# Attention by long convolution and routed experts on one core: zero fills, table steps, the q turn and late fetches in other places, and weight offsets read one tile at a time

## Chip, cores and metric

One core of a Trainium2 chip. The metric is the device time of one execution in microseconds; less is better.

## What is computed

The context is the key and the value of an attention that is a causal convolution; the normed input is its query. Then a layer of eight low-rank experts follows, of which each row takes two. Cut to what matters (H = 32 heads of 8 rows, B = 16, L = 512, rows of 512 numbers):

```python
kv = einsum('bhil,bhjl->bijhl', k_, v_)
y = irfft(rfft(kv, 2 * L) * rfft(ssm_kernel, 2 * L))[..., :L]
out = einsum('bijhl,bhil->bjhl', y + kv * D, layernorm(x))
x = x + out
n = layernorm(x)
routing_weights = softmax(n / norm(n) @ router_w)
rw, selected_experts = top_k(routing_weights, 2)
combine = rw / sum(rw), spread over the 8 experts
x = x + sum over e of combine[:, e] * (n @ Wa[e] @ Wb[e])
```

## The kernel before

All is float32. A head is one block of 128 rows by 512. The program runs in slots s = 0 to 48; slot s does the convolution of head s in eight units (`convolve(s, 0)` to `(s, 7)`, line 645, unit u with u//2 + 1 matmuls into one of three PSUM banks), which VectorE multiplies by sums of q (`weigh`, line 825) and adds up in two halves (`sum_pairs`, line 843). Beside it stand, for the next heads, the turn of c (`turn_c`, line 625), its products (`own_products`, line 802), the turn of q (`turn_q`, line 635) with ScalarE's copies out (`q_out`, line 478) and the sums of q (`q_sums`, line 816); for the head before, the turn back of the new x (`turn_x2`, line 659), ScalarE's copy of it (`keep_x2`, line 517) and the router's logits (`logits`, line 672). c, q and x2 are turned through one PSUM bank, `t_ps`; logits, ranks and the ends of the expert regions share another, `m_ps`.

Every four heads a quad is routed: `route` (line 871, 14 small VectorE steps), `ranks` on TensorE (line 685), `slots` (line 908), and GpSimd scatters the normed rows of the quad into regions by expert, in DRAM (`scatter`, line 435). The heads lie in four windows of 8, 8, 12 and 4 heads. When a window's last quad has its slots, VectorE makes a table in 17 steps (`make_table`, line 939): where each region ends, which rows and which expert each tile of 128 rows has, and where each row's outputs will lie (`out_of`). The first 12 steps (`TAB`) are what SyncE and TensorE read; the last 5 give `out_of`. SyncE then opens the window (`open_window`, line 319): it reads the ends, fills 128 rows with zeros behind each of the eight regions, waits for all scatters and fills, and loads the first rows. The window's tiles run in the next slots in positions: A turns the rows of one tile and the hidden block of another (`turn_rows`, `turn_hidden`), B makes the outputs of one tile and the hidden block of the next (`outputs`, `hidden`). There are 23, 23, 31 and 15 tiles, 92 in all; windows open in slots 11, 19, 31 and 35. A slot has 6 positions, 4 in slots 19 to 30, and 8 from slot 32 on, where no convolution is left. `PLAN` says which tile stands where. An expert's weights are picked by an offset that TensorE reads from the table into its registers, eight tiles at once, in `turn_rows` (line 700).

When all tiles of a window are stored, GpSimd fetches each head's two output rows per row into one of two buffers (`fetch`, line 443; `GATHER` gives the slot), VectorE adds them with their shares (`combine`, line 983), SyncE stores the head. From head 2 on a fetch waits until the head two before it is added.

Each engine has one queue in the order of its code: TensorE's order is in the loop from line 763, VectorE's from line 1007, ScalarE's from line 590, SyncE's (all plain DMAs) from line 381, GpSimd's (all indirect DMAs) from line 461.

```python
if i == 0 and q:
    pe.wait_ge(s_slot, q)
    if window_of_head(h) != window_of_head(h - 1):
        pe.wait_ge(s_tab, YTAB * window_of_head(h))
```

These lines of `logits` let the first logits of a window wait for all 17 steps of the table before (`YTAB`).

## Time and profile before

| | us |
|---|---|
| median of 3 runs | 827.38 (824.91 to 830.96) |
| profiled execution | 821.24 |
| its span, first to last instruction | 819.4 |
| TensorE busy | 675.2 (82%) |
| VectorE busy | 528.4 (64%) |
| ScalarE busy | 356.0 (43%) |
| GpSimd busy | 195.3 (24%) |
| moved by DMA | 151.15 MB, mean 184 GB/s |

PE is TensorE's matmuls, PEld its weight loads, DVE VectorE, ACT ScalarE, POOL GpSimd, SP SyncE; a q behind a name is the engine's sequencer. A wait reads: engine, line, and what released it. The granted clock is a share of TensorE's full clock.

### The profile page before, as it was taken

The page shows a single profiled execution, that of the slowest core. Times are in us where ns is not written, and L with a number is a line of the kernel's source. Part 1 is how long each engine was busy: PE and PEld are TensorE (multiplying, and loading weights), DVE is VectorE, ACT ScalarE, POOL GpSimd, SP SyncE. Part 2 cuts the span into 40 slices and gives each one's busy share as a digit, 9 for nine tenths or more (in the row PEclk, how much of TensorE's full clock was granted, in tenths as well). Part 3 has the DMA queues.
Part 4 walks back from the last instruction along what each step waited for, and adds up shares of the span by engine and source line. Part 5 has one row for each costly group of instructions (what it writes and reads, how often), then busy time and mean ns, then how long its engine had stood idle before and what let it go on. Part 6 is the DMA issues. An engine that isn't in the chain of part 4 may idle for free.

```text
span 819.4 us, 11826 instructions
## 1 busy us (share of the span) xinstructions
PE 675.2 (82%) x3524; PEld 524.3 (64%) x3524; DVE 528.4 (64%) x1048; ACT 356.0 (43%) x953; POOL 195.3 (24%) x200
## 2 busy tenths in 40 slices
PE   4898789776999999693999998999787994899930
PEld 3666677665877877572778777787565663566620
DVE  2888989976786778762788987888673333000333
ACT  4454345333454555350455644354233552455520
POOL 0000061050005000400108404630502054002443
PEclk9999999989999999896999999999897999799985
DMA  8674352337356444536547744663454489666896
GB/s 257 186 212 133 106 198 70 113 132 213 123 155 233 155 163 149 196 109 201 144 144 243 235 156 164 232 193 117 154 154 137 143 280 319 231 204 218 289 324 194
DMA packets 103389, 151.15 MB, mean 184 GB/s; under 512 B 9440, under 2 KB 49888, under 8 KB 103328
## 3 DMA queue, kind: packets, MB, share of 16 engines
q1 hardware_dynamic: 93088, 116.83, 44.7%
q0 software_dynamic: 10240, 33.56, 12.1%
q8 instruction: 31, 0.51, 0.3%
q14 instruction: 30, 0.25, 0.1%
HBM read 90.77 MB, written 59.59 MB: 184 GB/s over the span
## 4 chain that ended last, share of the span: by engine, by line
PE 58%; DVE 15%; DMA 11%; issue 6%; SPq 4%; ACT 2%; POOL 2%; POOLq 0%; DVEq 0%; ACTq 0%
PE y L655 28%; PE h_ps L724 8%; PE o_ps L739 7%; DMA got<-outputs,out_of 6%; PE xg_ps L713 4%; PE t_ps L631 3%; PE m_ps L681 3%; SPq L324 3%; DVE weighted L854 2%; DVE weighted L851 2%; DMA sorted_rows<-zeros 2%; DVE x L988 2%; PE t_ps L641 2%; DVE qs L820 2%; PE t_ps L668 1%
## 5 line engine op out<-in xcount | busy, mean ns | idle before, releaser
L655 PE MATMUL y<-pair,toep 128*128 128x320 f32 (+1 forms) x1280 | 341.4, 416 | 16.7 <-DVE weighted L840 15.3
L655 PEld LDWEIGHTS y<-pair,toep 128*128 128x128 f32 x1280 | 240.1, 195 | 78.1 <-issue 22.8
L724 PEld LDWEIGHTS h_ps<-wa,xg_turned 128*128 128x128 f32 x736 | 96.0, 198 | 61.2 <-issue 61.1
L988 DVE SCALAR_TENSOR_TENSOR x<-got,share,x 128x512 f32<-128x512 f32 x64 | 48.0, 751 | 118.9 <-DMA got<-outputs,out_of 117.8
L724 PE MATMUL h_ps<-wa,xg_turned 128*128 x736 | 104.7, 287 | 6.0 <-ACT hidden_turned L561 5.7
L840 DVE TENSOR_TENSOR weighted<-y,qs 128x320 f32<-128x320 f32 x128 | 62.5, 488 | 72.7 <-PE y L655 71.4
L415 POOL TENSOR_TENSOR rstd<-ve,minus_half 128x2 f32<-128x2 f32 (+3 forms) x25 | 20.0, 800 | 370.4 <-DVE ve L800 370.4
L453 POOL DMA_INDIRECT got<-outputs,out_of x64 | 75.9, 1185 | 117.4 <-DMA outputs<-yo 63.2
L739 PE MATMUL o_ps<-wb,hidden_turned 128*128 x184 | 101.4, 634 | 0.9 <-ACT yo L567 0.9
L713 PE MATMUL xg_ps<-cst,xg 128*128 128x128 f32 x368 | 59.8, 288 | 48.5 <-DMA xg<-sorted_rows 38.5
L440 POOL DMA_INDIRECT sorted_rows<-xn,slot_of x64 | 80.4, 1256 | 36.5 <-DVE slot_of L919 19.4
L549 ACT COPY xg_turned<-xg_ps 128x512 f32<-128x512 f32 x92 | 53.4, 581 | 74.6 <-PE xg_ps L713 74.4
L489 ACT COPY weighted<-weighted 128x288 f32<-128x288 f32 x64 | 27.1, 424 | 133.9 <-DVE weighted L840 133.9
L713 PEld LDWEIGHTS xg_ps<-cst,xg 128*128 128x128 f32 x368 | 46.4, 152 | 54.4 <-DMA xg<-sorted_rows 40.1
L567 ACT COPY yo<-o_ps 128x512 f32<-128x512 f32 x92 | 54.1, 588 | 51.7 <-PE o_ps L739 50.5
L820 DVE TENSOR_TENSOR qs<-qs 128x1536 f32<-128x1536 f32 x32 | 56.3, 1759 | 31.2 <-ACT qs L484 31.2
L837 DVE TENSOR_TENSOR weighted<-y,qs 128x256 f32<-128x256 f32 x128 | 53.6, 419 | 25.9 <-PE y L655 25.1
L854 DVE TENSOR_TENSOR weighted<-weighted 128x768 f32<-128x768 f32 x64 | 61.3, 958 | 6.1 <-DMA weighted<-in_x_turned_dram 3.9
L851 DVE TENSOR_TENSOR weighted<-weighted 128x768 f32<-128x768 f32 x64 | 60.7, 949 | 0.8 <-ACT weighted L490 0.8
L813 DVE TENSOR_TENSOR pair<-c_in 128x1536 f32<-128x1536 f32 x32 | 56.0, 1750 | 0.1
L520 ACT ACTIVATE x<-t_ps 128x512 f32<-128x512 f32 x32 | 19.1, 597 | 84.3 <-PE t_ps L668 84.3
L631 PEld LDWEIGHTS t_ps<-cst,c_row 128*128 128x128 f32 x256 | 39.5, 222 | 16.8 <-issue 12.9
(100 smaller groups left out, 722.1 us busy)
## 6 DMA issues: line engine op xcount, KB each, us to landing
xg<-sorted_rows SPq DMA_DIRECT2D x92, 256.0 KB, 3.9
outputs<-yo SPq DMA_DIRECT2D x92, 256.0 KB, 3.1
c_in<-in_c_t_dram SPq DMA_DIRECT2D x32, 352.0 KB, 4.8
sorted_rows<-zeros SPq DMA_DIRECT2D x39, 256.0 KB
x<-in_x_t_dram SPq DMA_DIRECT2D x32, 256.0 KB, 5.0
c_row<-in_c_flat_dram SPq DMA_DIRECT2D x32, 256.0 KB, 3.7
toep<-padded_taps SPq DMA_DIRECT2D x32, 256.0 KB, 4.2
weighted<-in_x_turned_dram SPq DMA_DIRECT2D x32, 256.0 KB, 3.3
```

Of the source, the lines that this page charges most:

```text
L440: nc.gpsimd.indirect_dma_start(sorted_x, bass.IndirectOffsetOnAxis(slot_of[:, k, h:h + 1], 0), xn[:, h % XR, :], None).then_inc(s_sc[h % X ...
L453: nc.gpsimd.indirect_dma_start(got[:, h % GR, k, :], None, outputs_of[win], bass.IndirectOffsetOnAxis(out_of[:, k, h:h + 1], 0)).then_inc( ...
L631: turned = pe.matmul(t_ps[:, n * P:(n + 1) * P], c_row[:, n * P:(n + 1) * P], less_sum, start=(n == 0), stop=(n == NB - 1), skip_group_che ...
L655: product = pe.matmul(y_ps[no % YB][:, 0:hi - lo], toep[:, h % 2, (r - n) * P:(r - n + 1) * P], pair[:, h % 2, n, lo:hi], start=(n == 0), ...
L713: turned = pe.matmul(xg_ps[:, n * P:(n + 1) * P], xg[:, t % TR, n * P:(n + 1) * P], ident, start=(n == 0), stop=(n == NB - 1), is_transpos ...
L724: product = pe.matmul(h_ps[:, 0:RANK], xgt[:, n * P:(n + 1) * P], wa_flat[:, bass.ds(offsets[t] + n * RANK, RANK)], start=(n == 0), stop=( ...
L739: pe.matmul(o_ps[:], hidt[:, t % 2, :], wb_flat[:, bass.ds(offsets[t], L)], start=True, stop=True).then_inc(s_o, 1)
L820: nc.vector.tensor_tensor(q[:, :, 0:D0].rearrange("p n (d c) -> p n d c", d=3), repeated(own), shifted(own, B), ALU.add)\
L840: nc.vector.tensor_tensor(wt[:, r, 2 * STRIP + TAIL:W4 + CH // 2], y[:, 0:REC - 2 * CH], q[:, 2 * CH:REC], ALU.mult)\
L851: nc.vector.tensor_tensor(rolled, own, rolled, ALU.add).then_inc(s_sum, 1)
L854: nc.vector.tensor_tensor(rest, rest, rolled, ALU.add).then_inc(s_sum, 1)
L988: added = nc.vector.scalar_tensor_tensor(x[:, h, :], got[:, h % GR, k, :], share[:, k, h:h + 1], x[:, h, :], ALU.mult, ALU.add)
```

## The change

Zero fills: `clear_rows` issues them in the slot before the window opens, two in each of its first four positions, each pair ahead of that position's tile loads and stores; `open_window` keeps only the waits. The weights of the experts are loaded in slots 3 to 6 instead of 0 to 3; heads are stored a slot later.

Table steps: the ends are copied out of `m_ps` at once (`keep_ends`), and only that copy is waited for by the next logits; the table's other steps are two functions, `make_table` behind `weigh(s, 5)` and `find_outputs` behind `weigh(s, 6)`. Likewise `route` is `first_choice` (5 steps) and `second_choice` (9).

q turn: `turn_q` moves ahead of the third expert position and of `turn_x2`; `turn_x2` moves behind `convolve(s, 4)`, and units 4 to 7 stand one expert position later. The waits on `t_ps` change with it, and so does ScalarE's order.

Weight offsets: `weights_of(t)` reads one entry, between `outputs` and `hidden`.

Late fetches: eight more buffers lie in `pair` and `qs`, which no convolution needs by then; heads from 9 on use them, and from slot 33 on up to four heads are fetched in a slot.

```diff
-TAB, YTAB = 12, 17
+TAB, YTAB = 13, 18
...
-        while j < H and len(some) < (1 if s < H else 2) and done_slot(window_of_head(j)) < s:
+        while j < H and len(some) < (1 if s <= H else 4) and done_slot(window_of_head(j)) < s:
...
+def buffer_of(h):
+    return h % GR if h < EARLY else GR + (h - EARLY) % MORE
...
+            def clear_rows(win, e):
+                if e == 0:
+                    sp.wait_ge(s_tab, YTAB * win + TAB)
+                    ends[win] = loaded(mybir.EngineType.SP, table[0:1, win % 2, 0:E], ROWS - P)
+                sp.dma_start(sorted_x[bass.ds(ends[win][e], P), :].rearrange("p (n c) -> p n c", n=NB), no_row).then_inc(s_zero, 16)
...
             def weights(s):
-                if s < NB:
+                n = s - 3
+                if 0 <= n < NB:
...
+                    for win in range(NW):
+                        if s == opens(win) - 1 and p < E // 2:
+                            clear_rows(win, 2 * p)
+                            clear_rows(win, 2 * p + 1)
...
-                for h in fetched(s - 1):
+                for h in fetched(s - 2):
                     store(h)
...
-                if h >= GR:
-                    pool.wait_ge(s_fin, h - GR + 1)
+                i = buffer_of(h)
+                if h == EARLY:
+                    pool.wait_ge(s_wt, NU * H)
+                if uses_of(h) > 1:
+                    pool.wait_ge(s_fin, max(j for j in range(h) if buffer_of(j) == i) + 1)
...
-                        pe.wait_ge(s_tab, YTAB * window_of_head(h))
+                        pe.wait_ge(s_tab, YTAB * (window_of_head(h) - 1) + 1)
...
+            def weights_of(t):
+                win = window_of_tile(t)
+                if t == TFIRST[win]:
+                    pe.wait_ge(s_tab, YTAB * win + TAB)
+                offsets[t], = loaded(mybir.EngineType.PE, chunk_of(1, win, t - TFIRST[win], 1), (E - 1) * L)
...
                     if a is not None:
                         outputs(a)
                     if b is not None:
+                        weights_of(b)
                         hidden(b)
...
+                if following:
+                    turn_q(s + 1)
+                experts(s, 2)
+                if this:
+                    convolve(s, 4)
                 if back:
                     turn_x2(s - 1)
                     logits(s - 1)
-                experts(s, 2)
-                if following:
-                    turn_q(s + 1)
                 experts(s, 3)
                 if this:
-                    convolve(s, 4)
+                    convolve(s, 5)
...
                 if this:
                     weigh(s, 5)
+                if choosing:
+                    first_choice((s - 4) // QUAD)
+                if ended is not None:
+                    make_table(ended)
...
+                if this:
+                    weigh(s, 6)
+                if choosing:
+                    second_choice((s - 4) // QUAD)
+                if ended is not None:
+                    find_outputs(ended)
```

What the orders of three engines show. TensorE, one tile near the end of the program (`xg_ps` the turned rows, `o_ps` outputs, `h_ps` hidden), before:

```order
L730 MATMUL h_ps<-cst,hidden 128x128 [waits hidden_evacuated]
L739 REGISTER_ALU [waits outputs_evacuated,hidden_turned_out]
L739 MATMUL o_ps<-wb,hidden_turned 128x512
L724 ISA [waits hidden_turned_out,rows_evacuated]
L724 MATMUL h_ps<-wa,xg_turned 128x128
```

and now:

```order
L751 MATMUL h_ps<-cst,hidden 128x128 [waits hidden_evacuated]
L760 REGISTER_ALU [waits outputs_evacuated,hidden_turned_out]
L760 MATMUL o_ps<-wb,hidden_turned 128x512
L298 TENSOR_LOAD table
L745 ISA [waits hidden_turned_out,rows_evacuated]
L745 MATMUL h_ps<-wa,xg_turned 128x128
```

The read of one offset stands behind the outputs and ahead of the waits of hidden, in each of the 92 tiles; the reads of eight ahead of every eighth tile's turn are gone.

SyncE, slot 18, at whose end window 1 opens (`outputs<-yo` is the store of a tile, `xg<-sorted_rows` the load of one, `weighted` the turned x), before:

```order
L344 DMA outputs<-yo 128x512 [waits outputs_evacuated] x2
L283 TENSOR_LOAD table [waits table_steps]
L324 ISA
L324 DMA sorted_rows<-zeros 512x1x128
...
L283 TENSOR_LOAD table [waits rows_sent3,rows_sent2,zero_rows_written,rows_sent1,rows_sent0]
L339 ISA [waits rows_turned]
L339 DMA xg<-sorted_rows 128x512
```

and now:

```order
L298 TENSOR_LOAD table [waits table_steps]
L339 ISA
L339 DMA sorted_rows<-zeros 512x1x128
...
L332 DMA weighted<-in_x_turned_dram 128x4x128 [waits sum_steps]
...
L361 DMA outputs<-yo 128x512 [waits outputs_evacuated] x2
L298 TENSOR_LOAD table [waits rows_sent3,rows_sent2,zero_rows_written,rows_sent1,rows_sent0]
L356 ISA [waits rows_turned]
L356 DMA xg<-sorted_rows 128x512
```

All eight fills now stand ahead of the slot's last two stores; two stand ahead of the load of the turned x.

VectorE, slot 9, where window 0 gets its table (`slot_of` the slots, `weighted<-y` the weighing, `qs` the sums of q), before:

```order
L919 TENSOR_REDUCE slot_of<-at 128x2x4
L959 CAST table<-m_ps 1x8
...
L981 TENSOR_TENSOR out_of<-of_k,slot_of 128x2x8
L813 TENSOR_TENSOR pair<-c_in 128x4x384
L814 TENSOR_TENSOR pair<-c_in 128x4x64
L820 TENSOR_TENSOR qs<-qs 128x4x384
```

and now:

```order
L960 TENSOR_REDUCE slot_of<-at 128x2x4
L982 COPY ends_sb<-m_ps 128x8
L836 TENSOR_TENSOR pair<-c_in 128x4x384
...
L863 TENSOR_TENSOR weighted<-y2,qs 128x320
L1003 CAST table<-ends_sb 1x8
...
L1017 TENSOR_SCALAR table<-of_k 1x23
L860 TENSOR_TENSOR weighted<-y0,qs 128x2x128
L1034 TENSOR_TENSOR of_e<-of_e 128x8
```

One copy stands where 17 steps stood; the products and sums for the next head come right behind it, and the table's steps come behind the weighing of units 5 and 6.

## Rows read from the trace of the kernel before

**Rows 1.** Waits of all engines: who waited for whom, total us, times, longest.

```profile
DVE x L988 <- DMA got<-outputs,out_of: 117.8, 22, 55.7
...
POOL got L453 <- DVE x L988: 41.4, 17, 6.5
...
PE xg_ps L713 <- DMA xg<-sorted_rows: 38.5, 5, 12.6
...
PE m_ps L681 <- DVE out_of L981: 15.6, 3, 5.5
PE y L655 <- DVE weighted L840: 15.3, 7, 3.9
...
PE xg_ps L713 <- issue: 9.9, 7, 2.0
...
DVE weighted L854 <- DMA weighted<-in_x_turned_dram: 3.9, 1, 3.9
...
PE m_ps L681 <- DVE slot_of L919: 2.4, 4, 0.9
```

**Rows 2.** Busy time by stretch: length, PE, PEld, DVE, ACT, POOL, clock, DMA share, GB/s.

```profile
266.70:285.92 19.22, 19.22 (x111) 15.52 (x110) 13.91 (x25) 10.10 (x30) 1.25 (x3) 1.00 0.49 156
161.00:183.80 22.80, 17.77 (x78) 15.03 (x77) 18.35 (x46) 7.42 (x19) 11.14 (x12) 0.79 0.32 118
...
325.20:355.00 29.80, 23.16 (x122) 18.71 (x121) 18.62 (x46) 11.87 (x33) 11.00 (x12) 0.89 0.47 162
...
516.00:533.00 17.00, 17.00 (x96) 13.64 (x95) 15.15 (x27) 6.77 (x21) 9.73 (x8) 1.00 0.74 244
569.30:596.00 26.70, 21.18 (x107) 17.30 (x106) 19.08 (x46) 9.43 (x26) 12.18 (x11) 0.87 0.44 151
...
645.00:700.50 55.50, 38.65 (x224) 26.32 (x223) 19.80 (x58) 24.54 (x63) 22.14 (x23) 0.93 0.80 264
...
745.40:786.50 41.10, 37.90 (x207) 25.72 (x206) 11.85 (x16) 22.55 (x56) 17.49 (x18) 0.96 0.85 282
786.50:819.40 32.90, 1.04 (x2) 0.21 (x2) 12.21 (x17) 0.58 (x1) 13.47 (x14) 0.58 0.75 247
```

**Rows 3.** TensorE in order of time, the first turn of each window: start, us, idle before.

```profile
202.41 1.12 PE L713 MATMUL xg_ps<-cst,xg 128*128 128x128 f32 x4 [4.86 <-DMA xg<-sorted_rows]
...
384.56 1.11 PE L713 MATMUL xg_ps<-cst,xg 128*128 128x128 f32 x4 [12.58 <-DMA xg<-sorted_rows]
...
618.70 1.12 PE L713 MATMUL xg_ps<-cst,xg 128*128 128x128 f32 x4 [7.91 <-DMA xg<-sorted_rows]
...
700.56 1.11 PE L713 MATMUL xg_ps<-cst,xg 128*128 128x128 f32 x4 [11.54 <-DMA xg<-sorted_rows]
```

**Rows 4.** The chain that ended last, where window 1 opens: start, us, what.

```profile
368.70 1.99 SPq L283
...
380.03 1.68 SPq L283
...
381.87 2.64 DMA xg<-sorted_rows
```

**Rows 5.** Line 283, the reads of the table: ns min/median/max, first and last start.

```profile
L283 SPq TENSOR_LOAD <-table x16: 526/1294/2272, 188.5 to 754.2; - x16
L283 PEldq TENSOR_LOAD <-table x12: 1699/2358/5469, 196.9 to 761.5; - x12
```

**Rows 6.** Order of time in one tile after the last convolution.

```profile
714.12 1.10 PE L739 MATMUL o_ps<-wb,hidden_turned 128*128 x2
...
714.53 0.27 ACT L561 COPY hidden_turned<-h_ps 128x128 f32<-128x128 f32 x1
...
715.06 1.14 PE L724 MATMUL h_ps<-wa,xg_turned 128*128 x8
```

**Rows 7.** GpSimd in order of time: the first fetch of heads 16, 17 and 28.

```profile
749.55 0.94 POOL L453 DMA_INDIRECT got<-outputs,out_of  x1 [56.38 <-DMA outputs<-yo]
...
752.05 0.94 POOL L453 DMA_INDIRECT got<-outputs,out_of  x1 [0.30 <-issue]
...
799.87 0.94 POOL L453 DMA_INDIRECT got<-outputs,out_of  x1 [2.10 <-DVE x L988]
```

More of the change, by code:

```diff
@@ L61 @@
 GR = 2
+MORE = 8
 TR = 3
@@ L147, with uses_of @@
 GATHER = gathers()
-END = max(SLOTS, len(GATHER)) + 1
+END = max(SLOTS, len(GATHER)) + 2
+EARLY = sum(len(some) for some in GATHER[:H + 1])
+def buffer_of(h):
+    return h % GR if h < EARLY else GR + (h - EARLY) % MORE
+def uses_of(h):
+    return len([j for j in range(h + 1) if buffer_of(j) == buffer_of(h)])
 def fetched(s):
@@ L233, in build @@
         yo = sb("yo", [P, TR, L])
-        got = sb("got", [P, GR, 2, L])
+        got = sb("got", [P, GR, 2 * L])
+        spare = [a[:].rearrange("p i n c -> p (i n c)")[:, k * 2 * L:(k + 1) * 2 * L] for a in (pair, qs) for k in range(MORE // 2)]
+        fetched_to = [(got[:, i] if i < GR else spare[i - GR]).rearrange("p (k n) -> p k n", k=2) for i in range(GR + MORE)]
         y_ps = [bank(f"y{i}") for i in range(YB)]
@@ L267, in build @@
         s_yo = [sem(f"outputs_stored{i}") for i in range(TR)]
-        s_g = [sem(f"outputs_fetched{i}") for i in range(GR)]
+        s_g = [sem(f"outputs_fetched{i}") for i in range(GR + MORE)]
         s_got, s_part, s_fin, s_out = sem("slot_parts"), sem("first_share_added"), sem("head_finished"), sem("stored")
@@ L292, in _ @@
         def _(sp):
-            rows = {}
+            rows, ends = {}, {}
             no_row = zeros[:].unsqueeze(1).to_broadcast([P, NB, P])
@@ L317, in load_x_turned @@
                 sp.dma_start(wt[:, :, WX:WREC], x_turned[h]).then_inc(s_xt, 16)
+            def clear_rows(win, e):
[3 more added lines that the diff above has]
+                sp.dma_start(sorted_x[bass.ds(ends[win][e], P), :].rearrange("p (n c) -> p n c", n=NB), no_row).then_inc(s_zero, 16)
             def open_window(win):
-                sp.wait_ge(s_tab, YTAB * win + TAB)
-                ends = loaded(mybir.EngineType.SP, table[0:1, win % 2, 0:E], ROWS - P)
-                for e in range(E):
-                    sp.dma_start(sorted_x[bass.ds(ends[e], P), :].rearrange("p (n c) -> p n c", n=NB), no_row).then_inc(s_zero, 16)
                 for i in range(XR):
@@ L869, in lengths, with wide, masks_of, first_choice @@
                 nc.vector.tensor_scalar(nn2[:, lo:hi], nn2[:, lo:hi], 1e-24, None, ALU.max).then_inc(s_nn, 1)
-            def route(q):
+            def wide(a):
+                return a.unsqueeze(2).to_broadcast([P, QUAD, E])
+            lower = preference.unsqueeze(1).to_broadcast([P, QUAD, E])
+            def masks_of(q):
+                i0 = QUAD * q - FIRST[window_of_head(QUAD * q)]
+                return [masks[:, k, i0:i0 + QUAD, :] for k in range(2)]
+            def first_choice(q):
                 win = window_of_head(QUAD * q)
@@ L874, in route @@
                 done = [0]
-                wide = lambda a: a.unsqueeze(2).to_broadcast([P, QUAD, E])
-                lower = preference.unsqueeze(1).to_broadcast([P, QUAD, E])
-                i0 = QUAD * q - FIRST[win]
-                mask = [masks[:, k, i0:i0 + QUAD, :] for k in range(2)]
+                mask = masks_of(q)
                 def step(ins):
@@ L896, in route, with second_choice, step @@
                 step(nc.vector.tensor_tensor(mask[0], lg[:, 1], wide(red[:, 1]), ALU.is_equal))
+            def second_choice(q):
+                win = window_of_head(QUAD * q)
+                first = STEPS * q + CHOSEN
+                done = [0]
+                mask = masks_of(q)
+                def step(ins):
+                    done[0] += 1
+                    ins.then_inc(s_rt, 1)
+                    dve.wait_ge(s_rt, first + done[0])
                 step(nc.vector.scalar_tensor_tensor(lg[:, 2], mask[0], -HUGE, lg[:, 0], ALU.mult, ALU.add))
@@ L949, in step @@
                     dve.wait_ge(s_tab, first + done[0])
-                dve.wait_ge(s_end, win + 1)
-                ends = m_ps[:, 64:64 + E]
+                ends = ends_sb[:]
                 out = table[0:1, win % 2]
-                count, upto_e, jump, moved = (of_e[:, i] for i in range(4))
+                count, upto_e, jump = (of_e[:, i] for i in range(3))
                 some = full[:, 0:E * n].rearrange("o (e j) -> o e j", j=n)
                 over = passed[0:1, 0:tiles * E].rearrange("o (k e) -> o k e", e=E)
-                chosen = passed[:, 0:2 * n * E].rearrange("p (k i e) -> p k i e", k=2, e=E)
                 ks = cst[0:1, K_K:K_K + tiles]
@@ L973, in make_table, with find_outputs, step @@
                 step(nc.vector.tensor_scalar(out[:, E + MAXT:E + MAXT + tiles], of_k[0:1, 0, 0:tiles], float(E - 1), float(L), ALU.min, ALU.mult))
+            def find_outputs(win):
+                n = WINDOWS[win]
+                first = YTAB * win + TAB
+                done = [0]
+                count, upto_e, moved = of_e[:, 0], of_e[:, 1], of_e[:, 3]
+                chosen = passed[:, 0:2 * n * E].rearrange("p (k i e) -> p k i e", k=2, e=E)
+                def step(ins):
+                    done[0] += 1
+                    ins.then_inc(s_tab, 1)
+                    dve.wait_ge(s_tab, first + done[0])
                 hs = slice(FIRST[win], FIRST[win] + n)
```

65 lines of the change are left out of this document (29 added, 36 removed).

## Prediction

> **What bounds the kernel now.** I read the totals of waits first [rows 1], because TensorE is the busiest engine and does nearly everything in program order, then the stretches with busy times [rows 2], then each place where TensorE stood still. The reader should see three things. First, in an ordinary slot TensorE never waits: 19.22 us long with 19.22 busy in the first window, 17.00 with 17.00 busy in the second [rows 2]. Second, four kinds of slot are much longer, and the same few waits explain them: 38.5 us for the first rows of a window (five waits), 15.6 for the routing table of a window (three), 15.3 for VectorE's weighing (seven), 9.9 that the view calls "issue" (seven) [rows 1]; those are the waits behind the reads of eight offsets. Third, after the last tile TensorE has nothing to do: from 786.5 on it is busy 1.04 of 32.9 us [rows 2], and the end is set by heads fetched back two at a time, VectorE waiting 117.8 us for fetches and GpSimd 41.4 for VectorE [rows 1].
>
> So the bound is TensorE's order of work with about 80 us of avoidable waits up to the last tile, then the fetches.
>
> **The sum, made against the profiled execution (821.24 us; its span is 819.4). It is 0.7% under the median of the runs, 827.38, and the result is scaled back at the end.**
>
> **A. Zero fills moved one slot ahead: 30 us.** Opening window 1 is the clearest [rows 4]: SyncE has stored its last tile and turns to the ends at 368.70; it reads them (1.99), issues eight fills, waits until they have landed, and at 380.03 reads row numbers (1.68) and loads the first rows (2.64). TensorE goes on at 384.56 after 12.58 us idle [rows 3]. With the fills issued in the slot before, SyncE goes from 368.70 straight to 1.68 + 2.64 and some 0.2 of gaps: rows at 373.2, so 11.3 us earlier. One convolution unit now stands ahead of the last outputs of the slot instead of behind; I allow 1.7 for it. So 12.58 - 11.3 + 1.7 = 3 remain; with the slow restart (clock 0.79 to 0.89 in such stretches against 1.00, [rows 2]) I take 10.4. Window 2 idles 7.91; SyncE's last tile there is early, so nothing should remain: 9.5 with the restart. Window 0 idles 4.86, but only two of eight fills can move ahead of SyncE's wait for head 9: 2.4. Window 3 idles 11.54 [rows 3], and 1.6 before it; there the DMAs are the limit. 645.0 to 700.5 moved 264 GB/s at a share of 0.80 [rows 2], which is 330 at full share, and its 14.7 MB need 44 us of the 55.5. At most 11 can go; I take 8, as the fills now fall beside scatter and fetches. Sum 30. Bounds: 12, if late rows take the place of late zeros, to 40, if nothing remains.
>
> What the fills are moved past on SyncE: two at the head of the slot before the load of the turned x, two before the c row, the rest between tile loads and stores. In a slot of 17 to 19 us SyncE has room for 1 us each; in the last opening, where slots hold no convolution and are shorter, it has little, which is the other reason for 8.
>
> **B. Table steps cut in two and moved behind the weighing: 20 us.** Logits waited for all 17 steps because the ends stood in their PSUM bank; now one copy frees it. Three stretches hold those waits [rows 2]. 161.0 to 183.8: VectorE is busy 18.35, so it becomes the bound there; 18.8 instead of 22.8, 4 gone. 325.2 to 355.0: TensorE's 23.16 busy at a mean clock of 0.89 would be 20.6 at full clock, so 20.8 instead of 29.8, 9 gone. 569.3 to 596.0: VectorE busy 19.08, so 19.5 instead of 26.7, 7 gone. The table itself is ready later in its slot than now; its first reader is a slot away. Next late in these slots is VectorE, and two weighings wait behind the table steps, under at least one expert position on TensorE. Bounds 12 to 22.
>
> **C. q turned ahead of x2, choice of experts cut in two: 10 us.** Of the 15.3 us for line 840, 3.9 belong to E. The rest came behind the 14 routing steps and should shrink to a third where VectorE is the bound anyway, and to nothing in the other slots; the 2.4 for slots [rows 1] go, as logits come later. The wait for VectorE's own products stays: the q turn meets it where the x2 turn did. The wait that the x2 turn gains, for ScalarE's copies of q, lies behind a convolution unit. Bounds 3 to 14.
>
> **D. Offsets one at a time: 7 us.** Twelve reads of up to eight entries go, 9.9 us of idle TensorE [rows 1]; 92 reads of one come, each between outputs and hidden. The trace has no read of one entry. On TensorE's queue eight took 1.70 to 5.47, median 2.36; on SyncE's the same number took 0.53 to 2.27 [rows 5]. So the count alone does not set the time, and 0.53 for eight is a ceiling for the cheapest read of one. From below it costs nothing, and from above 2.36. I take 0.55, the nearest row. The cover: outputs start at 714.12 and run 1.10 in the row (the next matmul starts at 715.06), and hidden anyway waits for ScalarE's copy that ends at 714.80 [rows 6]. A read that starts behind the outputs' issue is free up to 0.65 us and costs its length less 0.9 beyond that. For slower reads while DMAs are dense I allow 3 us in all: 9.9 - 3 = 7. Bounds: 9.9 gained to 134 lost (second rival).
>
> By the Trainium skill ("DMA: Bandwidth & Descriptors", Latency and other measured facts) a tensor_load has a floor of about 600 ns, which compilers spread over four entries; that speaks against this change: 92 floors instead of 12, 48 us more of queue time as an estimate. SyncE's 0.53 for eight agrees with a floor of that size. By that rule alone, with no cover, the sum would be 48 us higher; with the cover above it is unchanged.
>
> **E. Weights fetched in slots 3 to 6 instead of 0 to 3: 2 us** of VectorE's 3.9 us wait for the turned x of slot 2 [rows 1], since two loads fewer stand before it; the seven fills of that slot stay. Bounds 0 to 3.9.
>
> **F. Late fetches into eight more buffers: 6 us.** Sixteen heads are fetched from 749.55 [rows 7], when tile 76 is stored. Twelve take until 799.87, 4.2 each, though GpSimd could issue two fetches in 2.5 (749.55 to 752.05). Eight more buffers take the wait for VectorE away, so twelve are issued by +30. But 745.4 to the end [rows 2] moves 282 x 41.1 + 247 x 32.9 = 19.7 MB, at 330 GB/s 60 us of today's 74, and the last four heads, which take 19.5 today (799.87 to the end of the span), still have to wait for the last tile, of a TensorE that now shares the DMAs with denser fetches (its tiles end at 786.5 now). I take 68 for 74. Bounds: 5 lost to 14 gained.
>
> **Sum:** 30 + 20 + 10 + 7 + 2 + 6 = 75; 821.24 - 75 = 746; times 827.38/821.24 is 752.
>
> **Rivals.** *The DMAs take back the late gain.* From 645.0 on they are at 0.75 to 0.85 [rows 2], and unthrottled fetches meet tile loads and zeros. For it: those shares. Against: in 745.4 to 786.5 TensorE is busy 37.90 of 41.1 us beside fetches, loads and stores [rows 2]. Price: A loses its 8, F becomes -3, so 75 - 17 = 58: 763, scaled 769. The Trainium skill (same page, SWDGE vs HWDGE vs iDMA) says that an engine takes turns between the queues of both kinds, which would give the tile loads only half while fetches are queued; no row here shows the turns.
>
> *A read of one entry is as dear as one of eight (the slower side).* Place: all 92 tiles. For it: TensorE's smallest read is 1.70, three times SyncE's [rows 5]. Against: equal counts differ four-fold. Price beyond 0.9 us of cover: 0.8 x 92 = 74 at the smallest, 1.46 x 92 = 134 at the median. With 78 gained elsewhere (75 + the 3) that gives 817 to 877, scaled 823 to 884. It decides from 78/92 = 0.85 us of overrun, a read of 1.75 us.
>
> *The early fills hold up SyncE.* At the slot's head it now waits for a table that is made later, with the turned x and the c row queued behind. For it: SyncE serves one queue. Against: the table is done a few us before the slot's end. Price: about 4 us in three openings, A at 18, so 63: 758, scaled 764. That the waits are gone and nothing is gained would need a hidden bound; [rows 2] show none: in the slots with the long waits VectorE is busy 19.08 at most, of 22.8 to 29.8.
>
> **How the numbers follow.** Forecast 0.62, 735 to 772 (C and F at their ends); DMAs 0.20, 769; fills 0.09, 764; dear reads 0.09, of which 0.05 are slower, 0.02 within and 0.02 faster. A measurement here can tell about 1%. Faster by over 1%: 0.93, within 0.02, slower 0.05. The range is 726, where A, B and C come in near their upper bounds, to 795, where the DMA rival comes with half of B; dear reads are left out.
>
> **What would show it.** Right: the waits for xg under 10 us, for out_of gone, the three table stretches near 19 to 21, "issue" before xg gone with reads of one under 0.9, GpSimd issuing twelve heads in some 30 us. Wrong: idle time before hidden in each tile (dear reads); xg waits of 10 us or more from slot 33 on, or TensorE's last tile over 42 us after tile 76 (DMAs).

## The result: 738.3 us, a tenth less, and the profile after

The changed kernel takes 738.27 us (median of 4 runs, 737.62 to 740.81) against 826.14 us for the kernel before, run beside it: a ratio of 0.894, 95% interval 0.889 to 0.899. The profiled execution took 737.62 us with a span of 735.8, 83.6 us under the one of before. The forecast was 752 with a range of 726 to 795: right in direction and range, with 75 us of gain worked out where 84 came.

First the waits of the changed kernel (who waited for whom, total us, times, longest), the answer to [rows 1]:

```profile
PE xg_ps L727 <- DMA xg<-sorted_rows: 18.5, 7, 4.7
...
POOL got L478 <- DVE x L1046: 5.9, 1, 5.9
DVE qs L843 <- ACT qs L509: 5.7, 1, 5.7
...
PE y L679 <- DVE weighted L860: 5.2, 4, 2.9
...
PE y L679 <- DVE weighted L863: 3.9, 5, 0.9
...
PE h_ps L745 <- ACT hidden_turned L586: 3.2, 4, 0.9
...
PE h_ps L745 <- issue: 0.8, 2, 0.5
```

TensorE's wait for the first rows has fallen from 38.5 to 18.5 us, that for the weighing from 15.3 to 9.1 (two rows now). GpSimd's wait for VectorE, 41.4 us before, is 5.9. The 15.6 us for the routing table and the 9.9 called "issue" ahead of the turned rows have no row any more.

Busy time by stretch (length, PE, PEld, DVE, ACT, POOL, clock, DMA share, GB/s), to lay beside [rows 2]: an ordinary slot of the first window, the three slots with a table, then the last window's opening and the stretch from tile 76 to TensorE's end.

```profile
266.53:285.80 19.27, 19.27 (x111) 15.54 (x110) 13.75 (x24) 12.05 (x32) 0.92 (x3) 1.00 0.50 157
150.61:171.14 20.53, 15.24 (x77) 11.68 (x76) 19.32 (x54) 7.90 (x20) 12.69 (x11) 0.97 0.53 152
305.06:325.66 20.60, 20.60 (x122) 16.87 (x121) 18.23 (x47) 11.52 (x31) 11.47 (x12) 1.00 0.65 219
...
520.96:541.91 20.95, 18.82 (x107) 15.04 (x106) 19.08 (x47) 8.93 (x23) 12.59 (x11) 1.00 0.51 173
589.00:632.00 43.00, 33.46 (x172) 22.83 (x172) 16.70 (x41) 18.38 (x46) 22.11 (x22) 0.88 0.92 320
...
675.00:712.00 37.00, 34.65 (x189) 22.61 (x189) 17.84 (x24) 20.55 (x52) 24.41 (x24) 1.00 0.93 333
```

An ordinary slot is what it was. The slots with a table took 22.8, 29.8 and 26.7 us, now 20.5, 20.6 and 21.0; the middle one holds no idle TensorE at all. The largest loss in one place before the tail is 589 to 632, where the last window is opened.

TensorE in order of time (start, length, what, idle before): the first turn of windows 0, 1 and 2, as in [rows 3], the two long waits at the opening of the last window, and two tiles that come up again under D.

```profile
188.53 0.66 PE L727 MATMUL xg_ps<-cst,xg 128*128 128x128 f32 x4 [3.44 <-DMA xg<-sorted_rows]
...
346.09 0.66 PE L727 MATMUL xg_ps<-cst,xg 128*128 128x128 f32 x4 [3.42 <-DMA xg<-sorted_rows]
...
559.68 0.66 PE L727 MATMUL xg_ps<-cst,xg 128*128 128x128 f32 x4 [2.06 <-DMA xg<-sorted_rows]
...
613.31 0.91 PE L727 MATMUL xg_ps<-cst,xg 128*128 128x128 f32 x4 [4.03 <-DMA xg<-sorted_rows]
...
622.15 1.12 PE L727 MATMUL xg_ps<-cst,xg 128*128 128x128 f32 x4 [4.66 <-DMA xg<-sorted_rows]
...
688.16 1.15 PE L745 MATMUL h_ps<-wa,xg_turned 128*128 x8 [0.33 <-issue]
...
702.58 1.15 PE L745 MATMUL h_ps<-wa,xg_turned 128*128 x8 [0.45 <-issue]
```

Window 1 opens with 3.42 us of idle TensorE and not 12.58, window 2 with 2.06 and not 7.91. The last opening has kept most of its loss: 11.54 and 1.6 us before, 4.03 + 4.66 now.

One more reading, of the whole. The busy row of the page's first part says that TensorE's 3524 matmuls took 675.2 us before and 655.1 now:

```profile
PE 655.1 (89%) x3524; PEld 507.8 (69%) x3524; DVE 525.3 (71%) x1052; ACT 364.8 (50%) x953; POOL 196.5 (27%) x200
```

So of the 83.6 us, 63.5 are idle time that went (819.4 - 675.2 = 144.2 before, 735.8 - 655.1 = 80.7 now) and 20.1 are the same matmuls done in less time, at a mean granted clock of 0.975 and not 0.933. The split is good to some 3 us: a kernel that turned out to be a repetition of this one (below) had 658.2 us of matmuls in a span of 736.1.

### The profile page after: what moved, and what is told of

Same layout as the page of the kernel before. It is cut to its first block, busy times and chain, and to the rows that moved or that the text cites. A ratio compares the mean times of both kernels' runs of the same rounds, so it can differ in the third digit from the quotient of the medians.

```text
span 735.8 us, 11921 instructions
## 1 busy us (share of the span) xinstructions
PE 655.1 (89%) x3524; PEld 507.8 (69%) x3524; DVE 525.3 (71%) x1052; ACT 364.8 (50%) x953; POOL 196.5 (27%) x200
## 4 chain that ended last, share of the span: by engine, by line
PE 57%; DVE 19%; DMA 8%; SPq 6%; issue 5%; POOL 4%; ACT 1%; POOLq 0%; DVEq 0%; ACTq 0%
PE y L679 27%; PE h_ps L745 9%; PE o_ps L760 8%; PE xg_ps L727 4%; DVE weighted L877 3%; PE t_ps L657 3%; DVE weighted L874 3%; PE m_ps L703 2%; DMA xg<-sorted_rows 2%; POOL pair L478 2%; SPq L339 2%; POOL qs L478 2%; DVE pair L836 2%; DVE qs L843 2%; DMA weighted<-in_x_turned_dram 2%
## 5 line engine op out<-in xcount | busy, mean ns | idle before, releaser
L679 PEld LDWEIGHTS y<-pair,toep 128*128 128x128 f32 x1280 | 233.8, 192 | 67.9 <-issue 8.7
L745 PE MATMUL h_ps<-wa,xg_turned 128*128 x736 | 102.7, 283 | 4.3 <-ACT hidden_turned L586 3.2
L462 POOL DMA_INDIRECT sorted_rows<-xn,slot_of x64 | 82.9, 1295 | 33.3 <-issue 17.1
L727 PE MATMUL xg_ps<-cst,xg 128*128 128x128 f32 x368 | 56.4, 276 | 18.5 <-DMA xg<-sorted_rows 18.5
L1046 DVE SCALAR_TENSOR_TENSOR x<-qs,share,x 128x512 f32<-128x512 f32 x22 | 16.5, 752 | 63.3 <-DMA qs<-outputs,out_of 62.9
L727 PEld LDWEIGHTS xg_ps<-cst,xg 128*128 128x128 f32 x368 | 44.1, 142 | 24.5 <-DMA xg<-sorted_rows 20.6
L508 ACT COPY qs<-t_ps 128x512 f32<-128x512 f32 x32 | 18.7, 585 | 78.1 <-PE t_ps L665 78.1
L657 PEld LDWEIGHTS t_ps<-cst,c_row 128*128 128x128 f32 x256 | 36.5, 207 | 15.8 <-issue 11.2
L657 PE MATMUL t_ps<-cst,c_row 128*128 128x128 f32 x256 | 37.2, 293 | 10.0 <-DMA c_row<-in_c_flat_dram 7.8
```

What stands on the lines that cost most here:

```text
L462: nc.gpsimd.indirect_dma_start(sorted_x, bass.IndirectOffsetOnAxis(slot_of[:, k, h:h + 1], 0), xn[:, h % XR, :], None).then_inc(s_sc[h % X ...
L657: turned = pe.matmul(t_ps[:, n * P:(n + 1) * P], c_row[:, n * P:(n + 1) * P], less_sum, start=(n == 0), stop=(n == NB - 1), skip_group_che ...
L679: product = pe.matmul(y_ps[no % YB][:, 0:hi - lo], toep[:, h % 2, (r - n) * P:(r - n + 1) * P], pair[:, h % 2, n, lo:hi], start=(n == 0), ...
L727: turned = pe.matmul(xg_ps[:, n * P:(n + 1) * P], xg[:, t % TR, n * P:(n + 1) * P], ident, start=(n == 0), stop=(n == NB - 1), is_transpos ...
L745: product = pe.matmul(h_ps[:, 0:RANK], xgt[:, n * P:(n + 1) * P], wa_flat[:, bass.ds(offsets[t] + n * RANK, RANK)], start=(n == 0), stop=( ...
```

## The experiments

The theory was the sum of the prediction, A to F. Seven runs each undo one part in the changed kernel ("after"), so that what each adds can be laid beside its term; each ratio is to the kernel before on the same chip. The us "above after" are differences from after's 738.27, and after was not run again beside these runs. Beside them the median of the kernel before lay between 823.05 and 827.27 us, so a difference of 3 or 4 us is at the edge of what they can tell.

**Offsets read eight at a time again (D).**

```diff
+                if k % 8 == 0:
+                    some = loaded(mybir.EngineType.PE, chunk_of(1, win, k, min(8, TILES[win] - k)), (E - 1) * L)
...
-                        weights_of(b)
```

> The changed kernel (738.3 us) with its offsets read eight at once ahead of every eighth tile's turn, as before; all else as changed. Theory: the 92 reads of one are hidden (0.30 or 0.57 us each in the trace, max 1.14), the twelve reads of eight stand open, so the 9.9 us of idle come back: 747 to 749, with about 10 us before xg put down to issue. Rival, dear reads: 92 reads cost what they save or more, so 738 or less.

Measured: 746.71 us (746.42 to 748.32), ratio 0.908 (0.902 to 0.915), 8.4 us above after. That is 0.3 us under the theory's range, and the wait is back, in the waits of this run:

```profile
PE xg_ps L735 <- issue: 8.5, 5, 2.6
```

So the 92 single reads are not as dear as twelve reads of eight, which ends the rival of dear reads. What single reads cost is seen in after itself, in line 298 (ns least/median/longest, first and last start):

```profile
L298 PEldq TENSOR_LOAD <-table x92: 296/432/1142, 188.7 to 706.9; - x92
L298 SPq TENSOR_LOAD <-table x16: 520/1470/3864, 169.4 to 680.8; - x16
```

Only two of 92 reads show, the two longest, 1.14 and 1.13 us, as 0.33 and 0.45 us of idle TensorE ahead of `hidden` (the last two rows of TensorE above).

**Zero fills at the opening again (A).**

```diff
             def open_window(win):
+                for e in range(E):
+                    clear_rows(win, e)
...
-                            clear_rows(win, 2 * p)
-                            clear_rows(win, 2 * p + 1)
```

> The changed kernel with the eight fills issued when a window opens, as before. Theory (term A): 25 to 30 us come back, 764 to 768, and the xg waits rise from 18.5 to about 40 us. Rival, the DMAs take it back: the fills only push tile loads aside, so half of it, about 753.

Measured: 763.85 us (763.58 to 765.66), ratio 0.929 (0.923 to 0.936), 25.6 above after. The wait for first rows goes from 18.5 to 41.6 us, so 23 of the 25.6 stand in one row:

```profile
PE xg_ps L725 <- DMA xg<-sorted_rows: 41.6, 5, 14.3
```

**Table steps in one piece ahead of the products again (B).**

```diff
                 if ended is not None:
                     keep_ends(ended)
+                    make_table(ended)
+                    find_outputs(ended)
...
-                        pe.wait_ge(s_tab, YTAB * (window_of_head(h) - 1) + 1)
+                        pe.wait_ge(s_tab, YTAB * window_of_head(h))
```

> The changed kernel with all table steps right behind the slots, and the next logits waiting for all of them, as before. Theory (term B): three waits of about 5 us and their slow restarts come back: 755 to 758. Rival: with the x2 turn now behind a convolution unit the wait starts later and is shorter, so 745 or less.

Measured: 754.32 us (752.86 to 756.09), ratio 0.918 (0.911 to 0.924), 16.1 above after and 0.7 under the theory's range, with this row among the waits:

```profile
PE m_ps L703 <- DVE out_of L1038: 10.5, 3, 3.9
```

**The same place, but logits wait for the copy alone** (the first half of that diff, without the change of the wait).

> As the run before (all table steps right behind the slots), but the logits wait for the copy of the ends alone. It tells the wait from the place. Theory: the wait was the cost, the place counts little: 736 to 742, no wait of m_ps for out_of. Rival, the place: products and q sums of the next head come 4 us late behind the steps and TensorE waits for them: 745 to 750.

Measured: 751.23 us (750.07 to 751.46), ratio 0.913 (0.907 to 0.920), 13.0 above after. Here my theory fell; the rival has the size about right (751.2 for 745 to 750), but not the path. The row of 10.5 us is indeed gone, and that brought 3.1 of the 16.1 us. TensorE waits elsewhere instead, in this run's waits:

```profile
PE h_ps L745 <- ACT hidden_turned L586: 8.8, 5, 4.2
PE y L679 <- DVE weighted L860: 7.4, 4, 4.2
```

In after these two were 3.2 and 5.2. How it comes about is read in order of time at the second table, VectorE, ScalarE and TensorE:

```profile
318.82 1.76 DVE L836 TENSOR_TENSOR pair<-c_in 128x1536 f32<-128x1536 f32 x1
...
326.25 0.16 DVE L969 TENSOR_TENSOR scaled<-scaled,red 128x4 f32<-128x4 f32 x1
...
326.45 0.20 ACT L568 ACTIVATE ex<-scaled 128x4 f32<-128x4 f32 x1 [5.90 <-DVE scaled L969]
...
327.54 2.07 PE L745 MATMUL h_ps<-wa,xg_turned 128*128 x8 [4.24 <-ACT hidden_turned L586]
```

The 17 steps run from 314.20 until VectorE turns to the products at 318.82, so all that it has behind them is 4.6 us late. ScalarE's exponential waits 5.90 us for two tiny VectorE steps, the copy of a tile's turned hidden rows is queued behind that exponential (it starts at 327.03), and TensorE waits 4.24 us for the copy. No data ties that copy to the table: the tie is the order on two engines. The two rows account for some 8 of the 13 us. Over the whole span TensorE's idle time is 5.9 us longer than in after, and its matmuls take 661.7 us and not 655.1, at a clock of 0.964 (658.2 and 0.968 in the repetition of after). Part of that is lost right here: from 312 to 333 the clock is 0.84, where after has 1.00 in the same slot (305 to 326).

**The q turn back behind the experts (first half of C).** The turn of x2 and three convolution units go back to their old places with it.

```diff
-                if following:
-                    turn_q(s + 1)
                 experts(s, 2)
+                if following:
+                    turn_q(s + 1)
...
-                if s + 1 < H:
-                    q_out(s + 1)
-                evacuate(s, 2)
+                evacuate(s, 2)
+                if s + 1 < H:
+                    q_out(s + 1)
```

> After, with the q turn put back (on TensorE behind the tile's experts, on ScalarE its eviction between unit 2 and unit 3; the convolution's units 4 to 6 go back by a place with it). The split route step stays. The prediction gave the q turn and the route step 10 us together; the trace of after, compared slot by slot with before, gives the seven slots with a route step and their neighbours 14 to 15 us. Theory: the q turn is most of that, so this run stands 7 to 12 us above after (745 to 750 us), and VectorE's wait for the turned q (5.7 us in after, 31.2 before) comes back to 25 us or more. Rival: the route step's place is most of it; then this run is 0 to 4 us above after (738 to 742 us), even where VectorE's wait comes back.

Measured: 755.19 us (752.48 to 757.01), ratio 0.916 (0.908 to 0.923), 16.9 above after: the theory's side, beyond its upper end. The waits of this run, then the slot at 240 us in order of time:

```profile
DVE qs L845 <- ACT qs L509: 25.4, 29, 5.7
...
PE h_ps L748 <- ACT hidden_turned L586: 10.8, 10, 1.8
...
PE m_ps L706 <- DVE slot_of L962: 2.4, 4, 0.9
PE m_ps L706 <- DVE ends_sb L984: 2.4, 3, 1.0
```

```profile
243.00 1.76 DVE L845 TENSOR_TENSOR qs<-qs 128x1536 f32<-128x1536 f32 x1 [1.14 <-ACT qs L509]
...
248.62 0.20 ACT L568 ACTIVATE ex<-scaled 128x4 f32<-128x4 f32 x1 [2.62 <-DVE scaled L971]
...
249.71 1.15 PE L748 MATMUL h_ps<-wa,xg_turned 128*128 x8 [1.64 <-ACT hidden_turned L586]
```

It is the chain of the run before: VectorE stands for q (1.14), the exponential behind it stands for VectorE (2.62), the tile's copy stands behind the exponential, TensorE waits 1.64. In after the copy of q is there in time, and the row of 25.4 us is 5.7.

**The 14 steps of the route in one piece again (second half of C).**

```diff
-                if this:
-                    weigh(s, 5)
                 if choosing:
                     first_choice((s - 4) // QUAD)
+                    second_choice((s - 4) // QUAD)
+                if this:
+                    weigh(s, 5)
```

> After, with the 14 steps of the route in one piece again ahead of VectorE's weighing of unit 5. The q turn stays in its new place. Theory: each of the eight routes holds the weighing of unit 5 and of what follows back by the second half of its steps, and the fill of TensorE's outputs behind it covers half of that: 3 to 6 us above after (741 to 744 us). Rival: the split carries the gain that the comparison of the slots showed: 8 to 14 us above after (746 to 752 us), and TensorE's wait for a weighed unit, 9.1 us in after over all such rows, doubles.

Measured: 742.99 us (742.48 to 749.69), ratio 0.903 (0.895 to 0.911), 4.7 above after. TensorE waits for a weighed unit 15.2 us (11.1 and 4.1), 9.1 in after. The theory holds, as far as a loss of this size can be told.

**The weights loaded from slot 0 on (E).** `n = s - 3` becomes `n = s`.

> After, with the loads of the experts' weights issued from slot 0 on instead of slot 3. The prediction gave the shift 2 us; the interval between two slots in which before still loaded them was 4.3 us shorter in after. Theory: the loads stood in front of the toeplitz loads that the convolution waits for, so this run is 2 to 5 us above after (740 to 743 us), all of it lost before slot 5. Rival: in after nothing waits for DMAs so early, the shorter interval is that of the zero fills and of the q turn: no difference, 737 to 739 us.

Measured: 741.95 us (739.46 to 742.45), ratio 0.899 (0.892 to 0.906), 3.7 above after, with the two kernels' runs overlapping. Where it is lost is plain all the same: the interval between the turns of c for heads 3 and 4 is 4.84 us longer than in after, with one wait of 4.6 us for the weighing in it (0.8 in after). Behind that wait stands VectorE, which waits for the turned x, as the prediction had it, and not for the toeplitz loads that the expectation names:

```profile
DVE weighted L877 <- DMA weighted<-in_x_turned_dram: 5.0, 1, 5.0
```

**Two buffers for the late fetches again (F).**

```diff
-        while j < H and len(some) < (1 if s <= H else 4) and done_slot(window_of_head(j)) < s:
+        while j < H and len(some) < (1 if s < H else 2) and done_slot(window_of_head(j)) < s:
...
-EARLY = sum(len(some) for some in GATHER[:H + 1])
+EARLY = H
```

> After, with the fetches of the heads' outputs as before: none ahead of the last tiles but the sixteen of the early slots, two a slot behind, and their sums stored a slot earlier. The prediction gave this part 6 us; the stretch from the landing of the last tile that is waited for to the end was 9.5 us shorter in after. Theory: the difference is that of the order of the fetches behind the last tile, 8 to 11 us above after (746 to 749 us). Rival: the early fetches of heads 9 to 15 take the DMA queues from the last window's rows, so without them TensorE's wait for loaded rows (18.5 us in after) falls by 4 us or more and this run is only 2 to 6 us above after (740 to 744 us).

Measured: 750.20 us (748.57 to 752.20), ratio 0.910 (0.902 to 0.917), 11.9 above after, the theory with 1.2 us more than its upper end. TensorE's wait for rows is 19.3, as in after (18.5), but that does not answer the rival: the early fetches are not gone in this run. GpSimd still issues twelve of them from 605.58 to 627.45, through the same opening, only more slowly. What they cost there shows in the last run of this section. GpSimd in order of time, the first fetch behind tile 76 and the first of the last four heads, first in after, then in this run:

```profile
675.54 0.94 POOL L478 DMA_INDIRECT qs<-outputs,out_of  x1 [53.08 <-DMA outputs<-yo]
...
717.74 0.94 POOL L478 DMA_INDIRECT pair<-outputs,out_of  x1 [10.78 <-DMA outputs<-yo]
```

```profile
676.73 0.94 POOL L478 DMA_INDIRECT got<-outputs,out_of  x1 [48.34 <-DMA outputs<-yo]
...
729.41 0.94 POOL L478 DMA_INDIRECT got<-outputs,out_of  x1 [2.64 <-DVE x L1046]
```

From the first of these fetches to the end of the span it is 72.1 us here and 60.3 in after. The last four heads start 11.7 us earlier in after, and they wait there for the last tile's store, no longer for VectorE.

The seven differences add up to 8.4 + 25.6 + 16.1 + 16.9 + 4.7 + 3.7 + 11.9 = 87.3 us; the whole change gave 826.14 - 738.27 = 87.9. That fit is closer than the runs allow. By each run's ratio to the kernel before, run beside it, the seven add up to 0.125 of its time, 103 us, where the whole change gave 0.106: in us D 12, A 29, B 20, C 18 and 8, E 4, F 13. By either count the parts overlap little, but one term is known to 4 us at best.

**Two runs that tell less than they should.** The first fetches the heads of the second window four slots later (`0 if s < H + 4` in the rule above); the second reads each offset twice.

> After, with the fetches of heads 9 to 15 and the sums behind them four slots later, out of the stretch in which the last window opens (589 to 632 us, DMA 92% busy, TensorE idle there for about 10 us) and into one with DMA at 75%. Theory: the fetches share the DMA queues with the zero fills and the first row loads of the last window; without them TensorE's two long waits for rows there (4.03 and 4.66 us) shrink by half or more, and the run stands 3 to 6 us below after (732 to 735 us). Rival: the waits come from the order on SyncE (the table's read, then fills and stores one behind the other); then the two waits stay within 1 us of what they were and the time within 2 us of 738, or the fetches only move their crowding to the tail, and the time rises by 2 to 5 us.

Measured: 741.08 us (739.10 to 743.36), ratio 0.896 (0.890 to 0.901), and the two waits 4.29 and 4.05 us. But the fetches didn't move: nothing holds GpSimd back between its last scatter and them, and the slot is only their place in its order. They were issued from 607.51 to 624.48, through the same opening. Only stores and sums moved.

> After, with the read of each tile's weight offset made twice in a row (92 more reads; the second value is used). A read took 0.30 or 0.57 us in after, 0.43 in the mean. Theory (one read is hidden behind the tile output ahead of it, with a cover of some 0.9 us a tile): two take 0.60 to 1.14 us, and only what exceeds the cover shows, 0 to 8 us in all: 738 to 746 us. Rival (TensorE's sequencer has no slack: each read already delays what is behind it): 92 x 0.43 = 40 us more, 770 to 780 us.

Measured: 738.63 us (737.88 to 739.83), ratio 0.894 (0.889 to 0.899). That is no answer: line 298 still shows 92 reads by TensorE, not 184, of 0.43 us in the median (the expectation calls this the mean; the mean in after is 0.47). Of two loads of one value only one was left in the program. The run is a repetition of after, 0.4 us from it; how much more reading TensorE would bear stays open.

**A better version: the fills once more.** SyncE in order of time at the last opening of after (start, time of the instructions, what):

```profile
600.91 0.33 SPq L361 DMA_DIRECT2D outputs<-yo  x1
605.34 1.32 SPq L339 DMA_DIRECT2D sorted_rows<-zeros  x2
606.84 0.62 SPq L356 DMA_DIRECT2D xg<-sorted_rows  x1
607.65 1.31 SPq L339 DMA_DIRECT2D sorted_rows<-zeros  x2
...
610.85 2.16 SPq L339 DMA_DIRECT2D sorted_rows<-zeros  x2
613.19 1.30 SPq L356 DMA_DIRECT2D xg<-sorted_rows  x1
614.67 1.77 SPq L339 DMA_DIRECT2D sorted_rows<-zeros  x2
...
618.82 0.90 SPq L356 DMA_DIRECT2D xg<-sorted_rows  x1
```

Between 600.91 and 605.34 stands the read of the ends, at 3.86 us the longest of all; then the tile loads come 6 us apart with fills and stores between them (606.84, 613.19, 618.82), where they came 2.4 to 3.9 us apart in the 15 us before the opening. And the tiles that are late are not the last window's: 60 tiles are turned before the one at 613.31, and the last window begins with tile 77. So first the fills in two steps:

```diff
-                        if s == opens(win) - 1 and p < E // 2:
-                            clear_rows(win, 2 * p)
-                            clear_rows(win, 2 * p + 1)
+                        if s == opens(win) - 1 and p < E // 4:
+                            for e in range(4 * p, 4 * p + 4):
+                                clear_rows(win, e)
```

> After, with a window's eight zero fills issued at the first two tile steps of the slot ahead of its opening, four at each, and not two at each of the first four. Theory: at the openings SyncE waits last for the zero fills (7.9 us over three of them) and the last fill's issue comes 3 us earlier here, so TensorE's idle time at the four openings (3.44, 3.42, 2.06 and 9.3 us) falls by 1.5 to 3 us each: 728 to 733 us. Rival: the fills that now stand ahead of the load of the turned x or of the stores push those back, which VectorE and TensorE wait for, or the scattered rows land as late as the fills: no gain or a loss, 737 to 741 us.

Measured: 734.46 us (733.36 to 735.82), ratio 0.889 (0.884 to 0.894), 3.8 under after, between the two. TensorE in order of time:

```profile
185.84 0.66 PE L727 MATMUL xg_ps<-cst,xg 128*128 128x128 f32 x4 [1.50 <-DMA xg<-sorted_rows]
...
343.49 1.11 PE L727 MATMUL xg_ps<-cst,xg 128*128 128x128 f32 x4 [3.50 <-DMA xg<-sorted_rows]
...
610.26 1.12 PE L727 MATMUL xg_ps<-cst,xg 128*128 128x128 f32 x4 [6.14 <-DMA xg<-sorted_rows]
...
619.36 1.11 PE L727 MATMUL xg_ps<-cst,xg 128*128 128x128 f32 x4 [4.36 <-DMA xg<-sorted_rows]
```

Window 0 gained 1.9 us and window 2 its whole 2.06, window 1 nothing, and the last opening lost 1.8. At window 1 the theory had the wrong last wait. In this run the chain of work that ended last goes there from the store of the slot's last tile (338.04) at once to the read of the row numbers (2.01 us from 338.56) and to the load of the first rows (2.69 from 340.75); no fill stands in it, and none does in after. Hence the second step, on top of this: the last window's fills three slots later and one at a time, its opening right ahead of its first tile.

```diff
-    return last_head(win) + 4
+    return last_head(win) + 4 if win < NW - 1 else H + 6
...
+def fills(win):
+    return opens(win) - 1 if win < NW - 1 else opens(win) - 2
...
+                        n = 4 if win < NW - 1 else 1
+                        if s == fills(win) and p < E // n:
```

> The run before this one (four zero fills a step), with the last window's eight fills issued three slots later (one fill at each tile step of slot 36) and that window opened in slot 38, right ahead of its first tile; until then the tiles of the third window go on as planned. Theory: TensorE's two long waits near 609 and 617 us (4.03 and 4.66 us in after, 6.1 and 4.4 in the run with four fills a step) are third-window row loads that stand on SyncE behind the read of the last window's ends, 3.9 us, and its fills, and share the DMA queues with 2 MB of zeros; with these gone from there they shrink to 2 us or less together, and the time falls to 724 to 730 us. Rival: the sixteen fetches of heads 8 to 15, which POOL issues in the same stretch, fill the queues by themselves; then waits of 5 us or more stay, and the time stays at 732 to 737 us; or the fills cost the same again where they now stand.

Measured: 727.39 us (median of 6, 725.95 to 728.01), ratio 0.880 (0.876 to 0.883): 10.9 under after, and the best of these kernels. TensorE from 600 us on:

```profile
615.88 0.66 PE L733 MATMUL xg_ps<-cst,xg 128*128 128x128 f32 x4 [1.01 <-DMA xg<-sorted_rows]
...
628.07 0.66 PE L733 MATMUL xg_ps<-cst,xg 128*128 128x128 f32 x4 [1.45 <-DMA xg<-sorted_rows]
...
636.20 0.66 PE L733 MATMUL xg_ps<-cst,xg 128*128 128x128 f32 x4 [2.16 <-DMA xg<-sorted_rows]
...
643.66 0.66 PE L733 MATMUL xg_ps<-cst,xg 128*128 128x128 f32 x4 [1.44 <-DMA xg<-sorted_rows]
```

Where 10.5 us were lost in the run before, 1.01 is left, though fourteen fetches (heads 9 to 15; the expectation's sixteen counts head 8, which goes earlier) are issued from 599.72 to 617.11, as before: by themselves they don't starve the tile loads, which ends the rival. The edit takes three things out of that place: the read of the ends, the place of the fills in SyncE's order, and their 2 MB. The trace speaks for the order. The tile loads here take nearly as long to land without the zeros (median 6.8 us from issue, between 598 and 622) as in after (8.2, between 600 and 622), against 3.9 over the whole of after, but they are issued 1.8 to 3.8 us apart and not 6. Some 5.6 us of waits have come in the fills' new place, 624 to 644 (the last three rows and two of 0.29 and 0.25), so the last window's fills are cheaper there but not free.

## Why the prediction was right, and which terms were off

**A, 30 forecast, 25.6 measured.** The mechanism held. Off was the last opening: "I take 8, as the fills now fall beside scatter and fetches". Two long waits of 8.7 us are left of 13.1, so about 4 went, and "the waits for xg under 10 us" did not come (18.5). At window 1, 3 us were to remain for the read of the row numbers and the first load, and 3.42 did. I had taken the turn at 700.56 in [rows 3] for the first of the last window; 64 tiles are turned before it in before, so it is a third-window tile, queued on SyncE behind an opening that it doesn't need. The last run shows it: with that opening and its fills out of its way the wait is 1 us.

**B, 20 forecast, 16.1 measured: right size, wrong reason.** The step that failed is "Logits waited for all 17 steps because the ends stood in their PSUM bank; now one copy frees it." With the steps in their old place the copy is worth 3.1 us; moving them behind the weighing, with the copy there, is worth 13.0. The move without the copy was not run. Of the 20 us, the three slots themselves gave 17.2: the first and the third came out at 20.5 and 21.0 where VectorE's busy time was to make them 18.8 and 19.5. The profile names the wait that ends last; what stood behind the 17 steps on VectorE had its own waiters, and they were next.

**C, 10 forecast, 21.6 measured (16.9 and 4.7).** The term was mis-sized at "Of the 15.3 us for line 840, 3.9 belong to E. The rest came behind the 14 routing steps". It counted TensorE's waits for VectorE alone. With the q turn back, TensorE waits for ScalarE's copies 10.8 us instead of 3.2 and for slots and ends 4.8 instead of none, and its matmuls take 662.9 us instead of 655.1, at a clock of 0.966: 7.6 + 4.8 + 7.8 = 20.2, of which shorter waits for rows and for weighed units give some 4 back. (Of the 7.8, 3.1 lie between after and its repetition.) The bound of 14 left out both the copies and the clock.

**D, 7 forecast, 8.4 measured.** Right. One read was taken as 0.55 and is 0.43 in the median; the cover was taken as 0.9, and the two reads that show give 0.7 to 0.8 (1.14 - 0.33, 1.13 - 0.45). Of the 3 us allowed for slow reads 0.78 came. By the Trainium skill ("DMA: Bandwidth & Descriptors", Latency and other measured facts) such a load has a floor of about 600 ns; the trace does not agree, with half of TensorE's 92 reads at 0.43 us or less and the shortest at 0.30.

**E, 2 forecast, 3.7 measured.** Two of the 3.9 us were expected back; TensorE's wait there went from 3.87 to 0.76, so 3.1 came.

**F, 6 forecast, 11.9 measured.** The term was mis-sized at "I take 68 for 74". Its 74 us, and the 60 that bytes over bandwidth made of them, begin at 745.4, 4.15 us ahead of the first fetch at 749.55. From the first fetch to the end it was 69.9 us before, so 64 was forecast there and 56 by bandwidth alone; it is 60.3 in after (675.54 to 735.8). TensorE kept its pace beside the fetches, 34.65 us busy of 37.0 at a DMA share of 0.93, and about half of the allowance of 8 was not needed. With two buffers the same stretch is 72.1 us, which gives the 11.9.

**The rivals.** Dear reads fell (first run). Half of A's last 8 did not come, but not because the DMAs took it back: it was SyncE's order, as the last run shows; F lost nothing to them. The early fills did hold up SyncE, at one opening, the last, and what stood behind them were tile loads, not the turned x and the c row.

**The sum.** B and A were 8 too high, C, F, E and D 21 too low; that 75 came near 87 is partly luck. (By the ratios above, A and B are right and the others some 30 too low.) What lies under part of it is the clock: I counted it in A and in one slot of B, and it is some 20 of the 84 us. The range was not worked out as stated: with C and F at their ends the sum gives 740 to 770, not 735 to 772; A, B and C at their upper bounds give 736, not 726, and the DMA rival with half of B 779, not 795.

## What to carry to other kernels

Before a dependency is cut, ask what else stands behind it in program order: here the cut alone was worth 3 us, and moving the steps as well, behind the work that others wait for, 13 more; and a tiny ScalarE instruction that waits for VectorE holds up every copy behind it. On a queue that is served in order, work for a later stage belongs behind the loads of the present one, as late as its own reader allows. Where stretches with long waits have a lower granted clock (0.79 to 0.89 in the three table stretches before, 0.97 to 1.00 there in after), a us of wait removed can give more than a us: 63.5 of idle time went, and 83.6 of the span.

## What the runs showed of the hardware that was not expected

A single-entry read by TensorE is of two kinds: 45 of the 92 took under 0.40 us and 31 between 0.50 and 0.70; what tells them apart was not found. SyncE's reads of up to eight entries took from 0.52 to 3.86 us, the longest at 601.3, at the start of the opening where the DMAs are 92% busy. And a tile load that takes 6 to 8 us to land did not stop TensorE as long as it was issued early: in the last run loads were that slow from 603 to 617 us, and TensorE waited 1.01 us for rows there.
